# Query stacks and shift rows of an expert tile: laid out by matrix products and ScalarE copies in place of transfers

## The diff under test

- The query product gives tokens on partitions; ScalarE writes three copies of its bf16 rounding, POOL the other parts, and eight products against an identity turn them into the 96-row stack, copied to SBUF by ScalarE in two copies. The query bias is a second product that adds the owner's row.
- The shift rows of a group are made by four products of two rows each and one ScalarE copy into the stack.
- Biases and affine terms of all 76 tiles are selected once by products of tables with a one-hot matrix of owners. The affine of the first norm is applied in the ScalarE copy after the transpose, and POOL adds the sum of a burst of four tiles before the back transpose; two steps of a burst move later.
- SyncE reads an owner once, not at each use.
- In the opening, keys have two buffers in turn, experts 4 to 7 are split by VectorE, the scatters follow expert 3, and rows of -1 are loaded with the keys from DRAM, filled there early, in place of three memsets.

```diff
-Q_PARTS, K_PARTS = (0, 0, 1, 0, 1, 2), (0, 1, 0, 2, 1, 0)
+Q_PARTS, K_PARTS = (0, 0, 0, 1, 1, 2), (0, 1, 2, 0, 1, 0)
@@ opening_steps
-        if e >= 2:
-            yield "scatter", 0, 2 * e - 4
-            yield "scatter", 0, 2 * e - 3
+        if e == POOL_SPLITS - 1:
+            for i in range(TOP * NT):
+                yield "scatter", 0, i
+    yield "biases", 0
+    yield "biases", 1
@@ turn_steps
-        put(4, ("stack", early))
+        put(7, ("stack", early, 0))
+        put(8, ("stack", early, 1))
...
-                 ("load_exp", burst), ("back", burst)]
+                 ("load_exp", burst), ("sum", burst)]
-        put(14, ("norm2", burst))
+        put(13, ("back", burst))
+        put(1, ("norm2", stored))
@@ SyncE
-                def stack(m):
-                    for part in range(3):
-                        sp.wait_ge(S["parts_ready"], n.take("parts_ready"))
-                        for g in range(len(Q_PARTS)):
-                            if Q_PARTS[g] == part:
-                                sp.dma_start(qst[g * HD:(g + 1) * HD, m % 3, :, :], q_parts[:, m % 2, part, :])\
-                                    .then_inc(S[f"q_loaded{m % 3}"], 16)
-                    elif what == "shift":
-                        m, g = at
-                        sp.wait_ge(S["ring_done"], n.now("ring_done"))
-                        sp.dma_start(qst[STACK:STACK + SHIFT, m % 3, GROUP * g:GROUP * (g + 1), :],
-                                     shift_rows[0:SHIFT * GROUP, g, :]).then_inc(S[f"shift_loaded{g}"], 16)
@@ GpSimd
-                pool.drain()
-                for i in range(3):
-                    pool.memset(kst[STACK:STACK + SHIFT, i, :, :], -1.0)
@@ TensorE
                 def query(m):
...
-                    pe.matmul(bank()[:, 0:P], wq[:, m % 2, 0:P], xgT[:, m % 2, :], start=True, stop=True)\
+                    out = bank()[:, 0:P]
+                    pe.matmul(out, xgT[:, m % 2, :], wq[:, m % 2, :], start=True, stop=False)
+                    pe.matmul(out, onehot[0:E, m:m + 1].to_broadcast([E, P]), bq[0:E, :], start=False, stop=True)\
                         .then_inc(S["ring_ready"], 1)
+                def stack(m, half):
+                    if half == 0:
+                        pe.wait_ge(S["parts_ready"], n.take("parts_ready"))
+                    out = bank()
+                    for i in range(GROUP):
+                        mm = pe.matmul(out[0:STACK, i * P:(i + 1) * P],
+                                       qs[:, m % 2, GROUP * half + i, :, :].rearrange("p g d -> p (g d)"), identb[:, :],
+                                       start=True, stop=True)
+                    mm.then_inc(S["ring_ready"], 1)
                 def shift(m, g):
                     pe.wait_ge(S["shift_split"], n.take("shift_split"))
-                    pe.matmul(bank()[0:SHIFT * GROUP, 0:P], peaks2[:, g, :, :].rearrange("p s h -> p (s h)"), identb[:, :],
-                              start=True, stop=True).then_inc(S["ring_ready"], 1)
+                    out = bank()
+                    for i in range(GROUP):
+                        mm = pe.matmul(out[STACK:STACK + SHIFT, i * P:(i + 1) * P], peaks2[:, g, :, i], identb[:, :],
+                                       start=True, stop=True)
+                    mm.then_inc(S["ring_ready"], 1)
@@ ScalarE
                     elif what == "shift":
-                        copied(shift_rows[0:SHIFT * GROUP, at[1], :])
+                        m, g = at
+                        act.activation(qst[STACK:STACK + SHIFT, m % 3, GROUP * g:GROUP * (g + 1), :],
+                                       entry()[STACK:STACK + SHIFT, 0:GROUP * P].rearrange("p (h t) -> p h t", h=GROUP),
+                                       ACT.Copy).then_inc(S["ring_done"], 1)
+                    elif what == "stack":
+                        m, half = at
+                        act.activation(qst[0:STACK, m % 3, GROUP * half:GROUP * (half + 1), :],
+                                       entry()[0:STACK, 0:GROUP * P].rearrange("p (h t) -> p h t", h=GROUP),
+                                       ACT.Copy).then_inc(S["ring_done"], 1)
```

More of the change, by code:

```diff
@@ L114 @@
     "logits_ready", "exps_ready", "operand_ready", "picked")]
-SEMAPHORES += [f"{name}{k}" for k in range(2) for name in ("wq_loaded", "wkv_loaded", "v_saved", "v_loaded", "shift_loaded")]
-SEMAPHORES += [f"{name}{k}" for k in range(3) for name in ("x_tile", "k_loaded", "q_loaded", "att_loaded")]
+SEMAPHORES += [f"{name}{k}" for k in range(2) for name in ("wq_loaded", "wkv_loaded", "v_saved", "v_loaded")]
+SEMAPHORES += [f"{name}{k}" for k in range(3) for name in ("x_tile", "k_loaded", "att_loaded")]
 class Tally:
@@ L235 @@
 BURST = 4
+POOL_SPLITS = 4
+BIASES = FT + 4
 BURSTS = RUN // BURST
@@ L388, in expert_steps @@
         yield from turn_steps(n)
-ENTRIES = {"scores": 1, "shift": 1, "turn_x": 1, "query": 1, "keys": 1, "values": 1, "turn_att": 1, "turn_x1": 1,
+ENTRIES = {"scores": 1, "stack": 1, "biases": 1, "shift": 1, "turn_x": 1, "query": 1, "keys": 1, "values": 1, "turn_att": 1, "turn_x1": 1,
            "up": 1, "down": 1}
@@ L633, in audio_tower @@
         whose = sb("whose", [P, B, TILES, 8])
+        onehot = whose[:, :, :, :].rearrange("p b t e -> p (b t e)")[:, 0:RUN]
+        minus = strict[:, :].bitcast(BF16)
         whose_sum = sb("whose_sum", [P, RUN])
@@ L704, in audio_tower @@
         xb = sb("xb", [P, TP])
[L705 removed]
+        wkv = sb("wkv", [P, 2, 2 * P])
         kf = sb("kf", [P, TP])
@@ L902, in experts @@
             def experts():
+                owners = {}
                 def owner_of(m):
-                    return sp.value_load(owner[0:1, m:m + 1], min_val=0, max_val=E - 1)
+                    if m not in owners:
+                        owners[m] = sp.value_load(owner[0:1, m:m + 1], min_val=0, max_val=E - 1)
+                    return owners[m]
                 def of_owner(table, e):
@@ L1069, in _ @@
             sp.wait_ge(S["ramps_ready"], 1)
+            for s in range(SHIFT):
+                sp.dma_start(saved_k[:, :, STACK + s, :].rearrange("b e (r n) -> (b e) r n", n=2 * P),
+                             minus[0:B * E, :].unsqueeze(1).to_broadcast([B * E, E * TP // (2 * P), 2 * P]))                    .then_inc(S["rows_filled"], 16)
             for b in range(B):
@@ L1114, in _ @@
             pool.memset(zeros[:, :], 0.0)
+            pool.drain()
+            pool.memset(minus, -1.0)
             pool.drain().then_inc(S["ramps_ready"], 1)
@@ L1176, in experts @@
                         m = at[0]
+                        own, parts = q_own[:, m % 2, :, :], qs[:, m % 2, :, :, :]
                         pool.wait_ge(S["rounded_ready"], n.take("rounded_ready"))
-                        pool.sem_inc(S["parts_ready"], 1)
-                        split(q_own[:, m % 2, :], [q_parts[:, m % 2, i, :] for i in range(3)], "parts_ready")
-                    elif what == "keys" and at[2] == 1:
[L1181 to L1184, removed]
+                        pool.tensor_tensor(own, own, parts[:, :, 0, :], ALU.subtract)
@@ new lines, in experts @@
+                        pool.drain()
+                        pool.tensor_copy(parts[:, :, 3:5, :], own.unsqueeze(2).to_broadcast([P, E, 2, HD]))
+                        pool.drain()
+                        pool.tensor_tensor(parts[:, :, 5, :], own, parts[:, :, 3, :], ALU.subtract)
+                        pool.drain().then_inc(S["parts_ready"], 1)
+                    elif what == "keys" and at[2] == 1:
+                        b, e = at[0], at[1]
+                        n.take("rounded_ready")
+                        if b or e < POOL_SPLITS:
+                            own, parts = kf_of[spare(b, e)][:, 0:T], kparts_of[spare(b, e)]
+                            pool.wait_ge(S["rounded_ready"], n.now("rounded_ready"))
+                            pool.tensor_tensor(own, own, parts[:, 0, 0:T], ALU.subtract)
+                            pool.drain()
+                            pool.tensor_copy(parts[:, 1, 0:T], own)
+                            pool.drain()
+                            pool.tensor_tensor(parts[:, 2, 0:T], own, parts[:, 1, 0:T], ALU.subtract)
+                            pool.drain()
+                            pool.tensor_copy(parts[:, :, T:TP], parts[:, :, 2 * T - TP:T])
+                            pool.drain().then_inc(S["k_split"], 1)
@@ L1185, in experts @@
                     elif what == "base":
                         m = at[0]
-                        pool.wait_ge(S[f"att_loaded{m % 3}"], n.take(f"att_loaded{m % 3}", 64))
+                        pool.wait_ge(S[f"att_loaded{m % 3}"], n.take(f"att_loaded{m % 3}", 32))
                         pool.wait_ge(S["ring_done"], turned[m])
-                        pool.tensor_tensor(xg[:, m % 6, :], xg[:, m % 6, :], rows1[:, m % 3, 0:P], ALU.add)
+                        pool.tensor_tensor(xg[:, m % 6, :], xg[:, m % 6, :], rows1[:, m % 3, :], ALU.add)
```

(77 more changed lines are left out.)

106 lines of the change are left out of this document (53 added, 53 removed).

## What the kernel has to compute

```python
def _expert(x, Wqkv, bqkv, Wo, bo, g1, be1, W1, bf1, W2, bf2, g2, be2):
    qkv = x @ Wqkv.T + bqkv
    ...
    attn = softmax(einsum('bhqd,bhkd->bhqk', q * scale, k))      # 8 heads of 16
    ctx = einsum('bhqk,bhkd->bhqd', attn, v) ... @ Wo.T + bo
    x = _layernorm(x + ctx, g1, be1)
    h = gelu(x @ W1.T + bf1);  h = gelu(h @ W2.T + bf2)
    return _layernorm(x + h, g2, be2)
_, idx = top_k(softmax(scores), 2)
return einsum('ebsd,bse->bsd', eo, gated)
```

## Baseline

| what | value |
|---|---|
| median of 3 | 3639.63 us (3634.98 to 3647.54) |
| profiled execution, its time / its span | 3646.44 / 3644.6 us |
| TensorE matmul busy in the span | 2772.5 us (76%) |
| VectorE / ScalarE / GpSimd busy | 1728.6 / 1814.9 / 618.4 us |
| DMA packets, of them under 512 B | 262525, 121473 |
| mean granted TensorE clock | 0.863 of full |

### Its profile

The page is one execution under the profiler, slowest core; times in us unless marked ns, Lnnn a source line. Parts: engine busy times, 40 slices in busy tenths (PEclk is TensorE's granted clock), DMA queues, the critical chain, the costliest instruction groups (busy, mean ns, idle before and its releaser), DMA issues.

```text
span 3644.6 us, 66852 instructions
## 1 busy us (share of the span) xinstructions
PE 2772.5 (76%) x23463; PEld 1960.6 (54%) x23463; DVE 1728.6 (47%) x4788; ACT 1814.9 (50%) x4216; POOL 618.4 (17%) x883
## 2 busy tenths in 40 slices
PE   7788763677776777777777775668878988887898
PEld 5456442455554555555555554345556556655676
DVE  4655650445555555454454552234444443444354
ACT  2223222466665566555555554746734853573443
POOL 2000024233224332343212212000000000000000
PEclk9977876788888888888888887789979997998999
DMA  4000014777666677767756562110000000000000
GB/s 178 1 35 0 1 62 163 185 182 186 181 170 175 183 179 176 190 174 194 181 142 156 143 147 66 37 40 1 1 12 9 1 1 12 5 1 13 5 1 5
DMA packets 262525, 327.51 MB, mean 90 GB/s; under 512 B 121473, under 2 KB 221426, under 8 KB 254642
## 3 DMA queue, kind: packets, MB, share of 16 engines
q1 hardware_dynamic: 258866, 317.10, 32.6%
q0 software_dynamic: 3328, 6.14, 0.6%
HBM read 235.90 MB, written 71.97 MB: 84 GB/s over the span
## 4 chain that ended last, share of the span: by engine, by line
PE 49%; DVE 13%; issue 11%; ACT 8%; SPq 5%; DVEq 3%; DMA 3%; POOL 3%; POOLq 2%; PEld 1%; PEldq 1%; ACTq 0%
PE ps L1477 5%; PE ps L1442 5%; PE ps L1790 5%; PE ps L1459 4%; PE ps L1304 3%; DVE peaks L2565 3%; PE ps L1922 2%; SPq L904 2%; PE ps L1501 2%; DMA qst<-shift_rows 2%; PE ps L1722 2%; PE ps L1510 2%; PE ps L1860 2%; PE ps L1884 2%; PE ps L1289 1%
## 5 line engine op out<-in xcount | busy, mean ns | idle before, releaser
L2565 DVE TENSOR_REDUCE peaks<-ps 128x1 f32<-128x748 f32 x608 | 558.9, 934 | 727.8 <-PE ps L1442 714.1
L2097 ACT ACTIVATE pt<-ps 128x384 f32<-128x384 f32 x1216 | 570.9, 492 | 502.0 <-PE ps L1459 494.1
L1459 PE MATMUL ps<-qst,kst 98*128 98x128 bf16 x3648 | 420.2, 234 | 202.3 <-DMA qst<-shift_rows 195.1
L1459 PEld LDWEIGHTS ps<-qst,kst 98*128 98x128 bf16 x3648 | 286.7, 104 | 370.1 <-DMA qst<-shift_rows 201.9
L1442 PE MATMUL ps<-kst,qst 96*128 96x374 bf16 x1216 | 336.5, 362 | 21.9 <-DVE peaks L2565 20.1
L1120 POOL TENSOR_TENSOR rstd<-var,minus_half 128x6 f32<-128x6 f32 x40 | 52.9, 1323 | 1734.4 <-DVE var L2807 1286.0
L1477 PE MATMUL ps<-pt,vst 128*32 128x128 f32 (+1 forms) x7296 | 291.9, 298 | 0.1
L1477 PEld LDWEIGHTS ps<-pt,vst 128*32 128x32 f32 (+1 forms) x7296 | 202.4, 118 | 56.2 <-issue 33.7
L1442 PEld LDWEIGHTS ps<-kst,qst 96*128 96x128 bf16 x1216 | 108.6, 108 | 36.4 <-DVE peaks L2565 30.1
L1424 PE MATMUL ps<-wkv,xb 128*128 128x128 f32 x384 | 65.3, 313 | 49.0 <-ACT kf L2084 49.0
L1124 POOL TENSOR_TENSOR q_own<-q_own,q_parts 128x128 f32<-128x128 f32 x76 | 32.4, 426 | 393.9 <-ACTq L2077 390.0
(11 more groups left out here) (630 smaller groups left out, 6440.4 us busy)
## 6 DMA issues: line engine op xcount, KB each, us to landing
kst<-saved_k SPq DMA_DIRECT2D x76, 1152.0 KB, 7.8
wf<-in_l SPq DMA_DIRECT2D x76, 512.0 KB, 4.8
saved_k<-kparts SPq DMA_DIRECT2D x192, 192.0 KB, 2.8
vst<-saved_v SPq DMA_DIRECT2D x76, 408.0 KB, 4.3
qst<-q_parts SPq DMA_DIRECT2D x456, 32.0 KB, 5.2
rows<-in_l_rows SPq DMA_DIRECT2D x76, 192.0 KB
saved_v<-vprod SPq DMA_DIRECT2D x32, 408.0 KB, 3.1
rows<-in_l_rows SPq DMA_DIRECT2D x76, 128.0 KB, 3.9
```

Of the source, the lines that this page charges most:

```text
L1459: mm = pe.matmul(out[:, c * P:(c + 1) * P], kst[0:STACK + SHIFT, m % 3, head, j * P:(j + 1) * P], qst[0:STACK + SHIFT, m % 3, head, :], st ...
L2097: act.activation(pt[:, u % (2 * GROUP), :], entry()[:, 0:H0], ACT.Exp, scale=float(HD) ** -0.5)\
L2565: v.tensor_reduce(peaks[:, g, head:head + 1], entry()[:, :, 0:T // 2], XY, ALU.max)\
```

## A guess before measuring

It took TensorE to set most of the expert stage, with shift-row waits its largest single wait, and GpSimd the opening. From 3640 us, minus 111 (stage), minus 50 (opening), plus 3 (end) gave 3482 us, range 3410 to 3565.

## Measured

Faster: a run takes 4.4% less time than it did.

The changed kernel takes 3485.16 us (median of 4, 3478.66 to 3486.69) against 3642.43 us for the kernel before beside it: a ratio of 0.9562, 95% interval 0.9547 to 0.9576, faster by 157 us. Its profiled execution has a span of 3484.2 us against 3644.6 us.

The account below looks back on a forecast made before the run.

Parts of the forecast that it names:

- The sum forecast: Whole kernel: 3640 - 111 - 50 + 3 = 3482 us, range 3410 to 3565.
- The opening was forecast at 50 us less: Opening, 508 to 649 us: two buffers, half the splits on VectorE and no memsets bring 141 us to about 90.
- The tiles were forecast at 111 us less: Expert stage, about 1620 us of tiles: 195 us of shift-row waits removed, 84 us of TensorE work added.
- The change removes that wait: the rows come by four products ... Minus 195 us: TensorE before the scores: shift rows by four products and a ScalarE copy, issued early, end 195 us of waits.
- Plus 84 us: TensorE in the tiles: added products cost 1.5 us a tile, 114 us over 76 tiles, less 30 in idle time.
- twice its term: TensorE, query bias product: estimated at 0.2 us a tile.
- The 30 us that were taken to fall into idle time: TensorE in the tiles: 30 of 114 us added work fits idle time left, 52 in 200 us less shift waits.
- The later steps of a burst cost about 3 us at the end: End of the expert stage: moving burst steps later adds about 3 us.
- SyncE reaches it behind some 20 us of other issues: SyncE's queue: the shift rows' transfer is late because some 20 us of other issues come first.
- That ScalarE has room: ScalarE in the tiles: busy 115 in 200 us, so about 2.2 us more copies a tile add nothing.
- The slow outcome: TensorE stalls at the stack for GpSimd's split, ring banks fill: 340 us more, about 3820 us; chance of slower 0.06.

## Review

### Why the prediction was right in its sum, and where its terms were wrong

The sum forecast was 3482 us; measured were 3485.16. The opening was forecast at 50 us less and came to 49.6 (first product of the tiles from 648.9 to 599.3 us). The tiles were forecast at 111 us less and came to 106.6. The way there was partly wrong, and two errors cancelled; that the sum came out so close is in part luck.

The main cause of the outcome: TensorE no longer waits for its operands behind SyncE's queue, and the opening is 50 us shorter. Before, that queue held, in one line, the query stack's six transfers with a wait for GpSimd's parts, six reads of the owner a tile, eight loads of a burst of four tiles, and then the shift rows; TensorE waited 195.1 us in all for those, mostly once per four tiles and for 7 to 12 us, and in the changed kernel not at all. Most of this gain does not need the layout by products: with both query stacks and shift rows put back on transfers the kernel took 3524.8 us, so 122 of the 157 us stay, some 50 of them the opening and some 72 the emptier and reordered queue and the other edits of the tiles. Two such edits alone in the kernel before saved 20 us (owner read once) and 34 us (burst loads issued three units later; the change moves them by two). The layouts by products add the last 35 to 40 us.

TensorE's time from the first scores to the last, in us, divides into busy and idle time:

| kernel | stage | busy | idle | of it for the shift rows | clock |
|---|---|---|---|---|---|
| before | 1572 | 1184 | 388 | 195 | 0.86 |
| before, owner read once | 1558 | 1194 | 364 | 148 | 0.85 |
| before, burst loads later | 1543 | 1185 | 358 | 180 | 0.87 |
| changed, both layouts by transfers | 1488 | 1233 | 255 | 85 | 0.87 |
| changed, shift rows alone by transfers | 1476 | 1251 | 225 | 1 | 0.90 |
| changed | 1465 | 1234 | 231 | 0 | 0.95 |

The step that failed is "The change removes that wait: the rows come by four products ... Minus 195 us". The wait did go, but neither by those products nor at that price. With the shift rows alone put back on transfers it was 1.2 us, and the kernel took 3509.8 us: once the query stack is out of the queue, and the burst's loads stand behind, the transfer is in time. And a microsecond of that wait is not a microsecond of time. From the kernel before to the changed one 195 us of it went and 157 us of idle time, since other waits grew by 38. From both layouts by transfers to the shift rows alone, 84 us of it went, 30 us of idle time, and 15 us of the kernel's time, with intervals that overlap. With the owner read once 47 us of wait and 20 us of time went; with the burst loads moved 15 us of wait and 34 us of time, as waits for VectorE fell too.

The step "Plus 84 us" for the added products is mis-sized the other way: TensorE was busy 50 us more. The forecast was 114 us of added work, of which 30 would fall into idle time. The added rows came to 121 us: 63.2 us for the stack, 27.0 for the shift products (60.9 against 33.9 us), and 30.7 for the query bias, twice its term (74.9 against 44.2 us for the query group). But the rest of TensorE's work in the tiles took some 70 us less, which the prediction left out: the score products fell from 420.2 to 403.0 us, the peak products from 336.5 to 311.8 us. This goes with the granted clock, 0.86 before and 0.95 after, though rows also move without it: with both layouts by transfers, at 0.87, the score products took 428.0 us. Doubling the stack's products left the time at 3486.3 us, so another eight products a tile were free at this place. That suggests, without proving it for the first eight, that the exposed part of the term was near zero. The 30 us that were taken to fall into idle time had no working behind them.

So the removed wait was worth 157 us of idle time and not 195, and the added work 50 us of busy time and not 84; the two errors, 38 and 34 us, cancelled.

"The later steps of a burst cost about 3 us at the end" missed the sign, by little: behind the last scores the kernel took 4 us less. It also asked the lesser question. With those steps at their old places in the changed kernel the time was 3523.3 us, 38 us more: GpSimd's new sum stands there between the last product and the back transpose, and TensorE waited 27.5 us for it. The later place makes most of the new step free. The edit that shows it moves the second norm, the store and the next burst's loads as well, so not all of the 38 us need be the sum.

"SyncE reaches it behind some 20 us of other issues" was right on the place and incomplete: part of those 20 us is time in which SyncE stands still for GpSimd, 5 us in the turn looked at. With the owner read once those stands grew from 110.7 to 242.1 us in all; leaving out three bias loads a tile on top gave nothing (3620.8 against 3626.8 us, overlapping intervals). That ScalarE has room held: it was busy 135 us more, and its wait for scores fell from 494.1 to 225.5 us. The slow outcome, TensorE stalled at the stack for GpSimd's split at 340 us, did not come: those waits were 17.0 us in all. Its sum used 84 us where all of the added work was to be exposed, which is 114 us and gives about 3850 us and not 3820.

In the opening, the total was right and its parts were not all so. The three memsets are 15.6 us, but the first key split started only 6.7 us earlier (531.25 to 524.57 us), since it then waits for the first keys. The eight splits, from the start of the first to the end of the last, took 49 us where they took 88, which is 39 us; and from there to the first product of the tiles it is 4 us less, as a load of the first tile's tokens of 12.01 us stands where the stack transfer of 7.8 us was. No run changed the opening alone.

By the Trainium skill, "Perfetto Trace Analysis", section "What 'DMA-bound' means", a kernel can be bound on the issuing engine's sequencer, whose track is then solid with transfer instructions. The trace agrees by half: SyncE's six largest waits are 233 us of 1572 us in the tiles before, and 917 of 1465 us after, so it was crowded; but three loads a tile fewer changed nothing, so its in-order waits counted more than its count of issues.

What stays open: how the 72 us of the tiles that remain without the layouts divide. 20 and 34 us were measured on the kernel before, and need not add; taking the first norm's affine off GpSimd was not tried alone. From the shift rows' transfer to their products the last 20 us are not waits, for TensorE's idle time was 225 us there and is 231 now; they lie in its busy time, 1251 against 1234 us, at a granted clock of 0.90 against 0.95, with more products. What raised the clock is not shown.

### What to carry to other kernels

A queue that serves in order makes every transfer as late as the slowest wait ahead of it: look at what the issuing engine stands for and what stands in front, before replacing the transfer that is seen waiting, and first move the urgent one forward or the large loads behind it. Price a removed wait by an experiment, or at least by the engine's whole idle and busy time, and not by its row; 84 us of it were worth 15 here, as other waits grew and work was added. Added work on an engine with many short waits may cost nothing, and doubling it is a quick test; a step put onto another engine needs a later consumer, or it becomes a new wait.

### What was not expected of the hardware

The granted clock of TensorE followed the layout more than the busy share. In the same 1465 us window it was 0.87 with both layouts by transfers, 0.90 with the shift rows alone by transfers, and 0.95 in the changed kernel, while TensorE was busy 1215.3, 1241.7 and 1233.7 us. With the query stacks alone by transfers it was 0.90 too, at 1185.4 us busy. A share below 1 means stretches at the lower of its two levels, 1.2 and not 2.4 GHz; the changed kernel has 625 more products in the window than the one with the shift rows alone by transfers, and 8 us less of busy time. Why the clock rose, no run here shows.
